# Second convolution's source fetched in attention's last chunks, first stage's weight steps, clears and stores reordered

### Which function is being tuned?

```python
# x: (16, 56, 56, 64); NH = 8 heads of KD = 8; FF = 256; EPS = 1e-06
x = x + _dwconv(x, pos_w, pos_b)                       # 3x3 depthwise
y = _layernorm(x, ln1_g, ln1_b)
q = y @ q_w + q_b;  k = (y @ k_w + k_b) * SCALE;  v = y @ v_w + v_b
lepe = _dwconv(v, lepe_w, lepe_b)                      # 5x5 depthwise
attn_w = softmax(einsum('bhqnd,bhknd->bhnqk', qh, kh) + mask_w)
vw = einsum('bhnqk,bhknd->bhnqd', attn_w, vh)
attn_h = softmax(einsum('bqwnd,bkwnd->bwnqk', qh, kh) + mask_h)
out = einsum('bwnqk,bknwd->bqwnd', attn_h, vw).reshape(...) + lepe
x = x + out @ out_w + out_b
y = _layernorm(x, ln2_g, ln2_b)
return x + gelu(y @ fc1_w + fc1_b) @ fc2_w + fc2_b
```

### What was edited?

The source of the second convolution is loaded inside attention's last image, at its third chunk, half by SyncE and half by GpSimd, after all scores are done; VectorE blanks the first half of the tile and GpSimd the second. In the fourth chunk VectorE makes all eight high relays before it normalises the last chunk, and GpSimd four of the low ones; the other four are made by GpSimd at the start of the second convolution. Attention's output is loaded there first.

In the first convolution the copies among attention's weight steps go from VectorE to ScalarE (`copies_on`), with the subtractions left on VectorE at the last group; the last layers' weight copies move in the same way (`highs_first`, `second_part`, `third_part`). The split of the later taps moves from the first stage's GpSimd into attention. The inverse of the deviation comes ahead of the clears of query heads; the mask heads and most value clears on ScalarE are spread over the normalisation; the stores of x1 come ahead of the spread of the masks. An allocator can put its semaphores into another one's list, so that it has no end of its own: this is done for three stages, and the last boundary keeps one barrier.

```diff
 P2 = 2 * W
+RELAY_C = 8
+RELAYS = C // RELAY_C
+RELAYS_AHEAD = 4
...
 
-    def __init__(self, nc, ctx, tag):
-        self.nc, self.ctx, self.tag, self.sems = nc, ctx, tag, []
-        ctx.callback(self.close)
+    def __init__(self, nc, ctx, tag, owner=None):
+        self.nc, self.ctx, self.tag, self.sems = nc, ctx, tag, owner.sems if owner else []
+        if owner is None:
+            ctx.callback(self.close)
 
     def close(self):
...
         self.band_row, self.input_row = band, 4 * pixels
+
+    def load_values(self, eng, q, v_d, x_in):
+
+        for r in range(RB):
+            m = 1 if r < 2 else 0
+            for s in range(2):
+                p = WB * r + 2 * (1 - s)
+                eng.dma_start(self.x[p:p + 30, q, s, m:m + JB, :].rearrange("p (a j) c -> p a (j c)", a=2),
+                              v_d[q, (r + 2) % RB].rearrange("a w t -> w a t")[26 * s:26 * s + 30]).then_inc(x_in, 16)
+
+    def blank_x(self, eng, q, framed):
+
+        eng.memset(self.x[:, q, :, :, :].rearrange("p s j c -> p (s j c)"), 0.0).then_inc(framed, 1)
+
+    def high(self, eng, g, done):
+
+        cs = slice(RELAY_C * g, RELAY_C * g + RELAY_C)
+        eng.tensor_copy(self.x_hi[:, cs].rearrange("p c n j -> p c (n j)"),
+                        self.x[:, :, :, :, cs].rearrange("p n s j c -> p c (n s j)")).then_inc(done, 1)
+
+    def low(self, eng, g, done):
+
+        cs = slice(RELAY_C * g, RELAY_C * g + RELAY_C)
+        eng.tensor_tensor(self.x_lo[:, cs].rearrange("p c n j -> p c (n j)"),
+                          self.x[:, :, :, :, cs].rearrange("p n s j c -> p c (n s j)"),
+                          self.x_hi[:, cs].rearrange("p c n j -> p c (n j)"), ALU.subtract).then_inc(done, 1)
 
 
...
+        w1, w2 = self.w1, self.w2
...
-        elif stage == 1:
-            return
-        elif stage == 2:
-            self.settled(dve)
-            dve.wait_ge(self.par, 16 * 13)
-            dve.wait_ge(self.unit, 1)
-            for n in range(2):
-                ordered(self.w_b, wf[n], C, C * n)
-            ordered(self.order, ident, C, 0)
-            done(carry(dve, self.ident_b[:, :], ident[:, :]))
-            done(carry(dve, self.b_wide[:, :], self.b_c[0:C, :].to_broadcast([C, 128])))
-            done(dve.tensor_tensor(self.g_k[:, :], self.g_c[:, :], self.scale[:, :], ALU.mult))
-        elif stage == 3:
-            self.settled(dve)
-            dve.sem_inc(self.early, 1)
-            dve.sem_inc(self.both_set, 1)
-            for n in range(3):
-                g = self.g_k if n == 1 else self.g_c
-                done(dve.tensor_tensor(wg[n][:, :], wf[n][:, :], g[:, :].to_broadcast([128, C]), ALU.mult))
-        elif stage == 4:
-            self.settled(dve)
-            for n in range(2):
-                ordered(w1, wg[n], 128, C * n)
-            done(carry(dve, w1v[:, :], wg[2][:, :]))
...
         else:
             self.settled(dve)
+            dve.wait_ge(self.copies, self.HIGHS)
             for n in range(2):
-                ordered(w2, wg[n], 64, C * n, less=w1)
-            done(dve.tensor_tensor(w2v[0:64, :], wg[2][0:64, :], w1v[0:64, :], ALU.subtract))
-            for h in range(2):
-                for g in range(2):
-                    hs = slice(64 * h, 64 * h + L)
-                    done(carry(dve, self.both[hs, 64 * g:64 * g + L], ident[hs, 64 * h:64 * h + L]))
+                self.done(dve.tensor_tensor(self.by_depth(w2, 64, C * n), self.by_head(self.wg[n], 64),
+                                            self.by_depth(w1, 64, C * n), ALU.subtract))
+            self.done(dve.tensor_tensor(self.w2v[0:64, :], self.wg[2][0:64, :], self.w1v[0:64, :], ALU.subtract))
+
...
+    def by_depth(self, t, n, at):
+
+        return t[0:n, at:at + C].rearrange("p (d s) -> p d s", d=KD)
+
+    def by_head(self, t, n):
+
+        return t[0:n, 0:C].rearrange("p (s d) -> p d s", d=KD)
+
+    def copied(self, ins):
+
+        ins.then_inc(self.copies, 1)
+
+    def copies_on(self, act):
+
+        ident, wf, wg = self.ident, self.wf, self.wg
+        act.wait_ge(self.prep, self.ZEROS)
+        act.wait_ge(self.par, 16 * 13)
+        for n in range(2):
+            self.copied(act.activation(self.by_depth(self.w_b, C, C * n), self.by_head(wf[n], C), ACT.Copy))
+        self.copied(act.activation(self.by_depth(self.order, C, 0), self.by_head(ident, C), ACT.Copy))
+        self.copied(act.activation(self.ident_b[:, :], ident[:, :], ACT.Copy))
+        self.copied(act.activation(self.b_wide[:, :], self.b_c[0:C, :].to_broadcast([C, 128]), ACT.Copy))
+        self.copied(act.activation(self.g_k[:, :], self.g_c[:, :], ACT.Copy, scale=SCALE))
+        act.wait_ge(self.copies, self.FACTORS)
+        for n in range(3):
+            g = self.g_k if n == 1 else self.g_c
+            self.copied(act.activation(wg[n][:, :], wf[n][:, :], ACT.Identity, scale=g[:, 0:1]))
+        act.wait_ge(self.copies, self.SCALED)
+        for n in range(2):
+            self.copied(act.activation(self.by_depth(self.w1, 128, C * n), self.by_head(wg[n], 128), ACT.Copy))
+        self.copied(act.activation(self.w1v[:, :], wg[2][:, :], ACT.Copy))
+        for h in range(2):
+            for g in range(2):
+                hs = slice(64 * h, 64 * h + L)
+                self.copied(act.activation(self.both[hs, 64 * g:64 * g + L], ident[hs, 64 * h:64 * h + L], ACT.Copy))
 
...
+
+    def highs_first(self, act):
+
+        act.wait_ge(self.par, 16 * 16)
+        act.activation(self.wo1[:, :], self.wo_f[:, :], ACT.Copy).then_inc(self.highs, 1)
+        act.activation(self.w1_g[:, :], self.w1_f[:, :], ACT.Identity, scale=self.g_c[:, 0:1]).then_inc(self.highs, 1)
+        act.activation(self.bias_p[0][:, :, :], self.bias_f[:, :, :], ACT.Copy).then_inc(self.highs, 1)
+        act.wait_ge(self.highs, 2)
+        act.activation(self.w11[:, :], self.w1_g[:, :], ACT.Copy).then_inc(self.highs, 1)
+
+    def second_part(self, act):
+
+        act.wait_ge(self.lows, 5)
+        act.activation(self.bias_p[1][:, :, :], self.bias_r[0][:, :, :], ACT.Copy).then_inc(self.highs, 1)
+
+    def third_part(self, act):
+
+        act.wait_ge(self.lows, 7)
+        act.activation(self.bias_p[2][:, :, :], self.bias_r[1][:, :, :], ACT.Copy).then_inc(self.highs, 1)
+        act.wait_ge(self.highs, 6)
         for k in range(3):
-            self.done(dve.tensor_copy(self.bias_3[32 * k:32 * k + 32, :, :], self.bias_p[k][32 * k:32 * k + 32, :, :]))
+            rows = slice(32 * k, 32 * k + 32)
+            act.activation(self.bias_3[rows, :, :], self.bias_p[k][rows, :, :], ACT.Copy).then_inc(self.highs, 1)
...
-        al = Alloc(nc, ctx, tag)
+        al = Alloc(nc, ctx, tag, setup.al)
...
+                if is_last(i) and v == 2:
+                    sp.wait_ge(framed[0], 1)
+                    for u in range(2):
+                        sp.wait_ge(v_io[u], 32 * NCH)
+                    shared.load_values(sp, 0, v_d, x_in[0])
 
             loop(sp, body, first)
             store_o(Image(B - 1, False), 3)
...
                     fill_q(pool, n2[0], 1 - w, Q_POOL, qx_in_sw)
                 if v % 2 == 0 and is_there(*n4):
                     fill_k(pool, n4[0], w, K_POOL, kx_in_sw)
+                if i.rows and i.at == B - 1 and v == 1:
+                    later.selectors(pool)
+                    later.place(pool, copied)
+                if i.rows and i.at == B - 1 and v == 3:
+                    later.parts(pool, copied)
+                    pool.wait_ge(later.split, later.SPLIT_STEPS)
+                    pool.wait_ge(later.pick_done, 2)
+                if is_last(i) and v == 2:
+                    pool.wait_ge(s_done, 14 * NCH)
+                    shared.blank_x(pool, 1, framed[1])
+                    pool.wait_ge(framed[1], 1)
+                    for u in range(2):
+                        pool.wait_ge(v_io[u], 32 * NCH)
+                    shared.load_values(pool, 1, v_d, x_in[1])
+                if is_last(i) and v == 3:
+                    for g in range(RELAYS_AHEAD):
+                        pool.wait_ge(relaid_hi, g + 1)
+                        shared.low(pool, g, relaid_lo)
 
             loop(pool, body, first)
 
...
                         mask_rows_t(dve, 0, 1, (range(0, 3), range(3, PAIRS))[j])
                     if turn and v == 3 and 2 <= j < 4:
                         put_mask(dve, 1, 1, j)
+                    if is_last(i) and v == 2 and j == 0:
+                        dve.wait_ge(s_done, 14 * NCH)
+                        shared.blank_x(dve, 0, framed[0])
+                if is_last(i) and v == 3:
+                    for q in range(B):
+                        dve.wait_ge(x_in[q], 16 * 2 * RB)
+                    for g in range(RELAYS):
+                        shared.high(dve, g, relaid_hi)
 
             loop(dve, body, first)
             normalise(Image(B - 1, False), 3)
...
-        al = Alloc(nc, ctx, tag)
+        al = Alloc(nc, ctx, tag, owner)
...
-            for q in range(B):
```

(135 more changed lines are left out.)

87 lines of the change are left out of this document (18 added, 69 removed).

### What does the profiler show before the change?

One profiled execution on the slowest core, in us unless ns is written; L12 is line 12 of the kernel. 1 busy time (PEld: TensorE's weight loads), 2 busy tenths in 40 slices (PEclk: granted clock), 3 DMA queues, 4 the chain that ended last, 5 costly groups with the idle time before them and its releaser, 6 DMA issues. The chain is left out here.

```text
span 364.0 us, 12635 instructions; the slowest of 8 cores (359.0 to 364.0 us)
## 1 busy us (share of the span) xinstructions
PE 282.6 (78%) x5206; PEld 207.9 (57%) x5206; DVE 253.1 (70%) x472; ACT 229.5 (63%) x409; POOL 176.4 (48%) x244
## 2 busy tenths in 40 slices
PE   2976601555699999899789999999498946877994
PEld 2776601421357777567567676766376946545663
DVE  4949989677656676888977675651298695888721
ACT  5993765476567677967457676645199515368871
POOL 8699898382233150514315051210196960269960
PEclk9999855555579999999999999999755796579998
DMA  3972067506757485767555676621179054001122
GB/s 74 183 154 48 5 129 154 125 16 150 177 124 164 108 174 124 170 138 158 127 109 111 145 172 144 139 40 32 25 196 192 15 117 61 5 1 26 47 48 66
DMA packets 71697, 38.14 MB, mean 105 GB/s; under 512 B 61336, under 2 KB 65560, under 8 KB 71640
## 3 DMA queue, kind: packets, MB, share of 16 engines
q1 hardware_dynamic: 67956, 34.62, 44.8%
q0 software_dynamic: 3008, 2.60, 2.9%
q10 hardware_dynamic: 676, 0.11, 0.2%
HBM read 9.08 MB, written 8.03 MB: 47 GB/s over the span
## 5 line engine op out<-in xcount | busy, mean ns | idle before, releaser
L1207 DVE TENSOR_REDUCE att_mm<-att_s_ps 128x8 bf16<-128x448 f32 x112 | 69.0, 621 | 35.2 <-PE att_s_ps L987 30.9
L1116 ACT ACTIVATE att_prob<-att_st_ps 128x448 f32<-128x448 f32 x84 | 45.6, 543 | 29.6 <-PE att_st_ps L1021 29.0
L1038 PEld LDWEIGHTS att_pv_ps<-set_vx,att_prob 128*56 128x56 f32 x1344 | 41.3, 131 | 17.2 <-ACT set_mask_f L1116 8.2
L1038 PE MATMUL att_pv_ps<-set_vx,att_prob 128*56 128x18 f32 x1344 | 44.3, 205 | 2.7 <-ACT set_mask_f L1116 1.3
L781 POOL DMA_DIRECT2D band_lo<-att_mneg x16 | 8.3, 526 | 71.6 <-ACT att_mneg L1104 64.2
L1098 ACT ACTIVATE att_qk_hi<-att_pj,set_bias 128x392 bf16<-128x392 f32 x32 | 18.8, 587 | 13.5 <-PE att_pj L938 12.7
L987 PE MATMUL att_s_ps<-band_hi,set_q_unit 120*56 120x448 bf16 x112 | 23.2, 410 | 5.2 <-DVE att_mm L1207 3.0
L1130 ACT ACTIVATE set_vx<-att_vf 56x224 f32<-56x224 f32 x64 | 25.8, 403 | 1.2
L938 PE MATMUL att_pj<-xn,set_w 128*64 128x392 bf16 x128 | 20.7, 408 | 7.0 <-DVE att_pj L1227 3.3
L1188 DVE SCALAR_TENSOR_TENSOR att_qk_lo<-att_pj,set_bias,att_qk_hi 128x392 bf16<-128x392 f32 x32 | 19.8, 621 | 8.5 <-ACT att_qk_hi L1098 8.4
L1116 ACT ACTIVATE set_mask_f<-att_st_ps 128x448 f32<-128x448 f32 x28 | 15.2, 544 | 14.8 <-PE att_st_ps L1021 14.6
(11 more groups left out here) (226 smaller groups left out, 829.1 us busy)
## 6 DMA issues: line engine op xcount, KB each, us to landing
att_k_hi<-att_qk_hi SPq DMA_DIRECT2D x16, 196.0 KB, 3.6
att_k_lo<-att_qk_lo SPq DMA_DIRECT2D x16, 196.0 KB, 4.1
pos_total<-inputs SPq DMA_DIRECT2D x4, 448.0 KB, 7.0
inputs<-in_x SPq DMA_DIRECT2D x16, 105.0 KB, 4.0
inputs<-v_scratch SPq DMA_DIRECT2D x16, 105.0 KB, 2.6
x_scratch<-pos_total SPq DMA_DIRECT2D x16, 98.0 KB
att_q_hilo<-att_qk_hi SPq DMA_DIRECT2D x8, 196.0 KB, 3.3
att_q_hilo<-att_qk_lo SPq DMA_DIRECT2D x8, 196.0 KB, 3.8
```

The source lines that it names most:

```text
L1038: ins = pe.matmul(pv_ps[v % 2][64 * h:64 * h + L, 18 * (4 * j + a):18 * (4 * j + a) + 18], prob[n % 4][:, 4 * h + a, :], vx[v][:, at:at + ...
L1116: act.activation(out, src, ACT.Exp).then_inc(exp_done, 1)
L1207: dve.tensor_reduce(mm[v % 2][:, NH * j:NH * j + NH], s_ps[j % 2][:, 0:S8].rearrange("p (s k) -> p s k", k=L), AX.X, ALU.max).then_inc(max ...
```

### How long did it take before?

| | |
|---|---|
| time, median of 3 runs | 365.17 us |
| the profiled execution, its own time | 365.79 us |
| its span (slowest core, core 2) | 364.0 us |
| spans of the 8 cores | 359.0 to 364.0 us |
| granted TensorE clock, mean by core | 0.845 to 0.858 |
| PE busy | 282.6 us, 78% |
| DVE busy | 253.1 us, 70% |
| ACT busy | 229.5 us, 63% |
| POOL busy | 176.4 us, 48% |

### Faster or slower?

The edit cost 2.0% of the run time.

The changed kernel takes 371.87 us (median of 4 runs, 371.65 to 373.42), where the kernel before takes 365.15 us in the same comparison. The ratio is 1.0205, with a 95% interval of 1.0175 to 1.0235: by the medians it is slower by 6.7 us. The profiled execution took 371.65 us, with a span of 369.9 us on core 7.

The account below looks back on a forecast made before the run. No engine alone was taken to bound the kernel, but a string of stages, each with its own limit. 4.2 + 1.5 + 2.5 - 0.7 + 4.2 = 11.7 us turned 365.2 into about 353.5 us, between 348.5 and 359.5.

Parts of the forecast that it names:

- the first convolution: First convolution: moving weight-step copies from VectorE, which shows no idle time before either of two sums, to ScalarE gains 4.2 us.
- the normalisation: Normalisation: inverse first, later taps' split moved away and stores ahead of mask copies gain 1.5 us, with ScalarE working more steps.
- the boundaries: Stage boundaries: VectorE idles 3.38 us after attention; three boundaries losing a semaphore clear and barriers each gain 2.5 us in all.
- the second convolution: Second convolution: sums wait 2.78 us for attention's output, then meet waits and weight steps; 4.2 us gained, TensorE's pace keeping part.
- relays before attention's last normalisation: End of attention: relays that VectorE must do before the last normalisation give back 0.7 us.
- the bands and not the fetch decide when products begin: Start of the second convolution: its bands decide when products begin, so the earlier fetch gains little there.
- The rival named in the prediction: Attention's last chunk: late source costs some 8 us, ScalarE returns first two gains; about 367 us. Within 1%: 0.04; slower: 0.02.

### Why was the prediction wrong?

The prediction was 353.5 us, a gain of 11.7 us, made of 4.2 for the first convolution, 1.5 for the normalisation, 2.5 for the boundaries, 4.2 for the second convolution, less 0.7 for relays before attention's last normalisation. The kernel came out 6.7 us slower.

- The main cause is the work put at the end of attention, the fetch and the relays ahead of the barrier. It was priced at 0.7 us and costs 14.4 us: with the fetch and the relays put back into the second convolution, and all the rest of the change kept, the kernel took 357.46 us in place of 371.87. TensorE's pause between the two stages went from 4.6 to 18.4 us, and to 3.9 us without that work. This is the step that failed.
- The price was wrong in three ways. First, so small a price supposes that the relays run mostly while VectorE waits for TensorE's last products, but on the slowest core the source lands only at 256.5 us, after TensorE's last product at 255.2 us: its tile comes free only once the last score product is done, at 240.5 us, and its transfers are issued from 244.2 to 249.0 us. Second, VectorE's eight casts, the high relays, take 8.65 us, and 3.86 us when GpSimd does not subtract at the same time. Third, and decisive, GpSimd's stage does not end with its work. Its closing drain ends 8.43 us later, and the barrier waits for it, 4.7 us beyond the last of the other engines. No row of the profile's page shows this drain, and the prediction has no term for it.
- The parts were taken away one by one. With the last normalisation put ahead of the relays, VectorE had normalised 10.1 us earlier and the kernel still took 372.01 us. With GpSimd's four low relays moved out of attention it took 363.41 us, with no relays there 360.4, and with GpSimd's half of the fetch given to SyncE as well 357.08; the pause was 8.9, 6.4 and 3.9 us. In the last of these the source still lands as late, at 251 to 256 us on the cores, so a late landing with nothing behind it costs nothing. The drain alone, brought about in the kernel before by one memset of 0.1 us after TensorE's last product, made that kernel 371.54 us, 6.9 us more than before.
- The second convolution: the prediction said that the bands and not the fetch decide when products begin. That held: they begin 18.5 us after TensorE's first row of the stage in every kernel, wherever the source was fetched. It counted 4.2 us, from the wait for attention's output (2.78 us) and from the weight steps on VectorE. The stage with its closing barrier is 4.1 us shorter, but about 1.0 of that is the boundary's, counted below. The wait was worth nothing: with the fetch and the relays put back, the sums still waited 2.2 to 3.3 us for attention's output, and the stage was 3.8 us shorter all the same. What gains, by the rows, is that fewer weight steps stand among the sums. In the kernel before the sums end 3.5 us after TensorE's last product for them, and 0.7 us after it with the fetch put back, so there was little more to win at TensorE's pace.
- The first convolution: 4.2 us were forecast from the weight steps on VectorE, and its sums end 4.0 us earlier (44.0 to 40.0 us, medians of the cores; 39.0 to 40.5 in the five other kernels that have this stage). Right.
- The normalisation: 1.5 us were forecast. From the end of those sums to attention's first row it takes 30.1 us in place of 30.2, though the boundary in it is 0.7 us shorter, so the stage itself lost 0.6. The wait for the inverse shrank from 1.62 to 0.39 us, but a wait of 1.32 us for ScalarE's root appeared, behind a copy of mask heads of 1.51 us. The trace's records of the closing barrier say what the stage waited for. Before, SyncE, which awaits the stores, arrived last on seven of the eight cores, 0.3 to 1.0 us after VectorE, 28.0 us after the sums' end in the median. After, ScalarE arrives last on all eight, 28.7 us after the sums' end, and SyncE 1.2 to 1.3 us ahead of it. So the stores had been the limit by a little, and after the change the crowded ScalarE is: it gave the gain back in full. No run changed ScalarE's list alone, so this rests on the traces.
- The boundaries: 2.5 us were forecast. Taking away a clear and its barriers is worth 0.7 us at attention's start and 0.7 at its end (the pause of 4.6 us becomes 3.9 with that part undone), and VectorE's idle time ahead of the last layers falls from 1.77 to 0.80 us. Together about 2.4 us, right.
- Without the part at attention's end the prediction would still have been too high in its gain. All the rest was counted at 12.4 us; with that part undone the kernel took 357.46 us where the kernel before took 364.37 in the same comparison, 6.9 us less. The terms above, as measured, come to 8.9 us: the first convolution 4.0, the normalisation -0.6, the boundaries 2.4, the second convolution 3.1. The median span of the cores is 8.9 us shorter too, over all executions of these two kernels. The slowest core gains less than the median core: cores 1, 3, 5 and 7 had spans like the other four before (361.1 and 360.8 us, means) and stand 2.4 us above them now (353.9 and 351.5). In the profiled execution three of the four are longer in attention, 185.3 to 185.6 us against 181.2 to 183.1 on the others, and of the work that the change moves only the split of the later taps lies there. The cause stays open.
- The rival named in the prediction, that the source lands late and holds VectorE and GpSimd ahead of the last normalisation for some 8 us, was the right place with too small a price and too small a chance. It lacked the drain, and it took the normalisation for what the end hangs on. Its figure of 367 us also had the first convolution's gain given back, which stayed.

The doubled casts bear on a page of the Trainium skill: "SBUF — State Buffer", section "Who interferes with whom", says that VectorE and GpSimd share a pair of ports, which one instruction holds for its whole length while the other engine is blocked, and that casts of VectorE can be of that kind. The trace agrees: of the eight casts the four that run beside GpSimd's subtractions (1.63 to 1.70 us each) take about 1.75 us each and the other four 0.55, and without the subtractions all eight take 0.56 us each.

### What carries over to other kernels?

Before late work is given to an idle engine at the end of a stage, look at what that engine still has to do to leave the stage. Here GpSimd needed 7.8 to 8.4 us after its last work, and 10.2 to 13.4 us where its own transfers landed late, and this was invisible as long as its work ended early. Work moved ahead of a barrier gains only if it ends before the other engines arrive; what is not needed sooner is cheaper behind the barrier, under work that already limits there, here the building of the bands. A share of busy time on the profile's page does not show such a tail: compare the last arrival at the barrier with the row that opens it.

### What did the runs show of the hardware that was not expected?

- In the attention stage, where GpSimd issues transfers of its own, its closing drain ended 7.75 us after its last work when that was an issue or a memset (7.74 to 7.77 us on all cores of four kernels), and 8.43 us after it when that was a low relay (all 16 cores of two). With its transfers landing late it ended 4.22 us after the last landing (all 16 cores of two). In the second convolution of the kernel before, where it issues none, the drain ended at 297.02 us, 0.07 us after its last row, and it does so in the first convolution and in the last layers too. That the tail belongs to blocks with transfers of GpSimd's own fits all of these, but no run took all such transfers out of attention, so it stays open.
- The trace-reading page of the Trainium skill, "Perfetto Trace Analysis", section "DMA Instruction — SWDGE (GPSIMD)", says that the row of a transfer issued by GpSimd ends when the descriptors are written and not when the data has moved. The trace agrees: the eight issues take 0.59 to 0.66 us each, and the median from issue to landing is 6.3 us.
- The tail does not shrink with the work before it: the memset of a single column of zeros, 0.1 us of work, has the same 7.75 us behind it.
